# GpSimd normalises both batches' probabilities in cross-attention, and its weight rests move behind the next step's normalisations

## The chip, the cores and the metric

The kernel runs on the eight cores of one Trainium2 chip. Each core has five engines that run their own instruction streams and meet at semaphores: TensorE (PE, with its weight loads as PEld), VectorE (DVE), ScalarE (ACT), GpSimd (POOL) and SyncE (SP, which issues most of the DMAs). The batch of 32 is cut into eight parts of four sequences, one per core, and the cores don't talk to each other. The metric is the device time of the slowest core in microseconds.

## The reference

One layer of a perceiver-like model on `x` (32, 64, 256) with a context (32, 128, 256), in float32. Three parts follow one another, each behind a layer norm and added to `x`: cross-attention, a selective scan, and a block with causal self-attention and a mixture of experts. The change lies in the first:

```python
q = rms_norm(x @ wq) ; k = rms_norm(x @ wk) ; k_ctx = rms_norm(ctx @ wk_ctx)      # 16 query heads, 4 key heads of 128
q, k = rope(q), rope(k)
scores = q @ concat(k_ctx, k).T / sqrt(128) + causal mask on the own keys
probs  = softmax(scores)                                                         # 128 + 64 keys
x = x + (probs @ concat(v_ctx, v)) @ wo
```

## The kernel before

A core holds four sequences of 64 tokens as two tiles of 128 tokens (two batches each). Cross-attention runs in eight steps; a step is one group of four query heads with one key head (`g`) on one token tile (`t`), in the order of `XA_ORDER` (L287): groups 0 and 1 on tile 0, then on tile 1, then groups 2 and 3 likewise. So steps 0 to 7, with step 5 the last of tile 0 (`TILE0_LAST`). The order of every engine is written out by hand; each engine takes its instructions strictly in order and stops at the first semaphore that isn't there.

Every float32 product is made of three products of a rounded high part and a low rest. A weight piece lands by DMA, ScalarE rounds it (`Weights.round`, L110), and the rest raw minus high is formed by VectorE or GpSimd (`Weights.rest`, L115, a TENSOR_TENSOR of 128x1024 with both inputs in SBUF). `XA_SPLITS` (L292) says which pieces fall to step s: the first list is rounded early in the step and its rest goes to VectorE, the second is rounded at the step's end and its rest goes to GpSimd:

```python
XA_SPLITS = [([4], [5]), ([6, 7], [8]), ([9], [10]), ([11], [12]), ([13], [14]), ([15], [16]), ([17], [18]), ([], [])]
```

So VectorE has two rests in step 1 and one in the others.

A step s, by engine:

- TensorE (`run`, L850): the query projection of step s + 2; `p_turn(s, 0)` (L837, transposes of batch 0's probabilities, which needs `pr_full[0]`); the context projection of step s + 2; `p_turn(s, 1)`; `q_turn(s + 1)` (L808); the value products of batch 0 (L847, L848); `k_turn(s + 1)` (L815, L817); those of batch 1; the key/value projection of step s + 2; the scores of step s + 1 (L828); the output product. The banks T are two and taken in turns: `q_turn` waits until ScalarE has copied batch 0's turned probabilities (L482), `k_turn` until VectorE has copied batch 1's (L619). Steps 6 and 7 have no projections of a step s + 2.
- ScalarE (`run`, L470): the exponentials of both batches (L457), the normalisation of batch 1 (L463, two halves), the rounding of the first list, the copy of batch 0's turned probabilities, squares and roots for step s + 2, the copy of the queries, the high part of the output, the rounding of the second list.
- VectorE (`run`, L604): the reciprocals of both row sums (`inverse`, L586), the rope of the queries (L552 to L555), the rests of the first list (L115), the copy of batch 1's turned probabilities (L619), the context keys, the copy of the keys (L582), the low part of the output (L629), the rope and values of step s + 2, the maxima (L591). In step 4 `skip_diagonals` (L601) follows; in step 6 the moments of tile 0 for the scan (L177, L180) stand ahead of the rest, and `first.normalise` (L196) behind L619.
- GpSimd (L726): `normalise(s, 0)` (L719), in steps 0 to 2 a DMA issue (L730), in step 6 `first.deviation` (L190, L192), then `norms(s + 2)` (L704, L699, L712, L699: the sum of the two rope parts and the scaling, for queries and then for keys), then the rest of the second list.

In step 6 TensorE turns the normalised tile 0 for the scan (`first.turn`, L201) between `k_turn` and the value products of batch 1; in step 7 it projects it (L214, L217) ahead of the turns. Behind step 7 a barrier closes the stage.

Of the kernel before, what the change touches and what calls it, by code (L numbers as in the profile page):

```python
# [19 lines left out]
ACT = mybir.ActivationFunctionType  # L20
# [41 lines left out]
class Kit:  # L62
# [5 lines left out]
    def sb(self, name, shape, dt=F32):  # L68
        return self.ctx.enter_context(self.nc.sbuf_tensor(f"{self.tag}_{name}", shape, dt))
# [7 lines left out]
    def sems(self, name, n=2):  # L77
        return [self.sem(f"{name}{j}") for j in range(n)]
# [213 lines left out]
XA_SPLITS = [([4], [5]), ([6, 7], [8]), ([9], [10]), ([11], [12]), ([13], [14]), ([15], [16]), ([17], [18]), ([], [])]  # L292
# [6 lines left out]
def cross_attention(nc, X, xd, d, w, tables, first):  # L299
# [6 lines left out]
    with ExitStack() as ctx:  # L306
# [19 lines left out]
        PR = [sb(f"PR{b}", [P, 2, KEYS]) for b in range(2)]  # L326
        nmax, rsum, rinv = ([sb(f"{n}{b}", [P, 2]) for b in range(2)] for n in ("nmax", "rsum", "rinv"))
# [14 lines left out]
        S_full, nmax_full, exp_full, rinv_full, pr_full, pv_done = (  # L342
            sems(n) for n in ("S_full", "nmax_full", "exp_full", "rinv_full", "pr_full", "pv_done"))
# [58 lines left out]
        def _(act):  # L402
# [54 lines left out]
                    act.activation(PR[b][:, pair, :], S[b][:, pair, :], ACT.Exp, bias=nmax[b][:, pair:pair + 1],  # L457
                                   accum_out=rsum[b][:, pair:pair + 1]).then_inc(exp_full[b], 1)

            def normalise(s, b):  # L460
                act.wait_ge(rinv_full[b], s + 1)
                for pair in range(2):
                    done = act.activation(PR[b][:, pair, :], PR[b][:, pair, :], ACT.Copy, scale=rinv[b][:, pair:pair + 1])  # L463
                done.then_inc(pr_full[b], 1)

            def context_split(t):
                act.wait_ge(ctx_in[t], 16)
                act.activation(CT[:, HI, :, CT_TILE[t]], ctx_raw[:, :, CT_TILE[t]], ACT.Copy).then_inc(ct_hi, 1)

            def run(s):  # L470
                exps(s, 0)
                exps(s, 1)
                normalise(s, 1)
                for j in XA_SPLITS[s][0]:
                    w.round(act, j)
                if s == TILE0_LAST + 2:
                    first.low_rank(act, scan_banks[1])
                bank, n = t_use["p", s, 0]
                act.wait_ge(T_full[bank], n + 1)
                if s:  # L480
                    act.wait_ge(pv_done[0], s)
                act.activation(PT[0][:], T[bank][:, :].rearrange("p (a n) -> p a n", a=2), ACT.Copy).then_inc(T_read[bank], 1)  # L482
                if s + 2 < XA_STEPS:
                    project_q(s + 2)
                    project_context(s + 2)
                if s + 1 < XA_STEPS:
                    q_copy(s + 1)
                if s == TILE0_LAST + 2:
                    first.magnitude(act, scan_banks[0])
                    first.exponential(act)  # L490
                act.wait_ge(pv_done[1], s + 1)
                if s:
                    act.wait_ge(wo_done, s)
                act.activation(OT[:, HI].rearrange("p h (b l) -> p b h l", b=2),
                               PO[:, :, :].rearrange("p b (h l) -> p b h l", h=REP), ACT.Copy).then_inc(ot_hi, 1)
                if s + 2 < XA_STEPS:
                    project_kv(s + 2)
                if s == TILE0_LAST + 1:
                    first.keep(act, scan_banks[0])
                for j in XA_SPLITS[s][1]:  # L500
                    w.round(act, j)
# [17 lines left out]
            for s in range(XA_STEPS):  # L519
                run(s)  # L520
# [157 lines left out]
        @block.gpsimd  # L678
        def _(pool):
            pool.memset(lneps[:], LN_EPS)  # L680
            pool.memset(eps[:], RMS_EPS)
            pool.memset(mhalf[:], -0.5).then_inc(var_full, 1)
            pool.wait_ge(var_full, 1)

            def deviation(t):

                pool.wait_ge(mv_full, t + 1)
                pool.tensor_tensor(rstd[:, t:t + 1], mv[:, t, 1:2], lneps[:], ALU.add).then_inc(dev_full, 1)
                pool.wait_ge(dev_full, t + 1)
                pool.tensor_tensor(rstd[:, t:t + 1], rstd[:, t:t + 1], mhalf[:, 0:1], ALU.pow).then_inc(rstd_full, 1)  # L690

            deviation(0)
            pool.dma_start(ident_r[:], d["ident"]).then_inc(mask_in, 16)
            pool.dma_start(mask_r[:], d["xmask"]).then_inc(mask_in, 16)

            def norms(s):

                def scaled(heads):
                    return pool.tensor_tensor(qn[s % 2][:, heads, :], t1[s % 2][:, heads, :],  # L699
                                              rs[s % 2][:, heads, None].broadcast_to([P, heads.stop - heads.start, HD]), ALU.mult)  # L700

                bank_q, n_q = j_use["q", s]
                pool.wait_ge(J_dve[bank_q], n_q + 1)
                pool.tensor_tensor(t1[s % 2][:, 0:4, :], t1[s % 2][:, 0:4, :], t2[s % 2][:, 0:4, :], ALU.add).then_inc(t_sum, 1)  # L704
                pool.wait_ge(rs_full, 2 * s + 1)
                pool.wait_ge(t_sum, 2 * s + 1)
                if s >= 2:
                    before = t_use["k", s - 2]
                    pool.wait_ge(T_full[before[0]], before[1] + 1)
                scaled(slice(0, 4)).then_inc(qn_full, 1)  # L710
                pool.wait_ge(rope_full, s + 1)
                pool.tensor_tensor(t1[s % 2][:, 4, :], t1[s % 2][:, 4, :], t2[s % 2][:, 4, :], ALU.add).then_inc(t_sum, 1)  # L712
                pool.wait_ge(rs_full, 2 * s + 2)
                pool.wait_ge(t_sum, 2 * s + 2)
                scaled(slice(4, 7)).then_inc(qn_full, 1)

            def normalise(s, b):
                pool.wait_ge(rinv_full[b], s + 1)
                pool.tensor_tensor(PR[b][:], PR[b][:], rinv[b][:, :, None].broadcast_to([P, 2, KEYS]), ALU.mult).then_inc(pr_full[b], 1)  # L719

            first.constants(pool)
            w.rest(pool, 1)
            norms(0)
            deviation(1)
            norms(1)
            for s in range(XA_STEPS):  # L726
                normalise(s, 0)
                if s < len(CONVERTED_TABLES):
                    table, source = CONVERTED_TABLES[s]
                    pool.dma_start(tables[table][:], d[source]).then_inc(tables["converted_in"], 16)  # L730
                if s == TILE0_LAST + 1:
                    first.deviation(pool)
                if s + 2 < XA_STEPS:
                    norms(s + 2)
                for j in XA_SPLITS[s][1]:
                    w.rest(pool, j)

        @block.tensor
        def _(pe):
# [1013 lines left out]
```

## Time and profile before

| | |
|---|---|
| time, median of 3 runs (lowest, highest) | 302.38 us (301.52, 302.41) |
| time of the profiled execution | 301.73 us |
| its span on the slowest core (core 2) | 299.7 us (cores: 296.7 to 299.7) |
| granted TensorE clock, mean of the cores | 0.983 to 0.994 |
| busy: PE, PEld | 87%, 78% |
| busy: DVE, ACT, POOL | 61%, 63%, 48% |
| cross-attention, from the start to the barrier | 0 to about 117.8 us |

A row of a timeline gives the start in microseconds from the span's start, the duration, the engine, the line of the kernel, what is written and read with its shape, and in brackets how long the engine sat idle before it and whose work it waited for. Neighbouring instructions of one kind are one row with a count. The durations of instructions that follow each other overlap a little. The granted clock is a share of 2.4 GHz: 1.00 is 2.4 GHz, 0.50 is 1.2 GHz.

### The profile page before, as it was taken

The page shows a single profiled execution, that of the slowest core. Times are in us where ns is not written, and L with a number is a line of the kernel's source. Part 1 is how long each engine was busy: PE and PEld are TensorE (multiplying, and loading weights), DVE is VectorE, ACT ScalarE, POOL GpSimd, SP SyncE. Part 2 cuts the span into 40 slices and gives each one's busy share as a digit, 9 for nine tenths or more (in the row PEclk, how much of TensorE's full clock was granted, in tenths as well). Part 3 has the DMA queues.
Part 4 walks back from the last instruction along what each step waited for, and adds up shares of the span by engine and source line. Part 5 has one row for each costly group of instructions (what it writes and reads, how often), then busy time and mean ns, then how long its engine had stood idle before and what let it go on. Part 6 is the DMA issues. An engine that isn't in the chain of part 4 may idle for free. (4 is left out here: it accounts for less than half of the span.)

```text
span 299.7 us, 5536 instructions; the slowest of 8 cores (296.7 to 299.7 us)
## 1 busy us (share of the span) xinstructions
PE 261.1 (87%) x1902; PEld 234.3 (78%) x1902; DVE 182.2 (61%) x417; ACT 187.8 (63%) x595; POOL 145.0 (48%) x152
## 2 busy tenths in 40 slices
PE   5587988889879696888967999999998799999994
PEld 4476967879769585454547899999997689999993
DVE  3677876666697526688984444434443446776762
ACT  3467997787778475798912466555544476566631
POOL 3387595585674441134410376776556034344342
PEclk9869999999999799999999999999999999999999
DMA  5997962620272021100000203432334415563001
GB/s 143 318 328 259 153 173 72 191 76 0 70 209 73 0 71 37 36 2 0 0 0 3 70 2 79 120 81 93 105 107 137 129 54 163 167 190 116 2 1 35
DMA packets 9883, 28.96 MB, mean 97 GB/s; under 512 B 1184, under 2 KB 2592, under 8 KB 9632
## 3 DMA queue, kind: packets, MB, share of 16 engines
q1 hardware_dynamic: 9024, 26.16, 28.5%
q0 software_dynamic: 688, 2.39, 4.0%
q8 instruction: 15, 0.25, 0.3%
q14 instruction: 12, 0.10, 0.1%
q10 hardware_dynamic: 144, 0.07, 0.1%
HBM read 29.13 MB, written 0.26 MB: 98 GB/s over the span
## 5 line engine op out<-in xcount | busy, mean ns | idle before, releaser
L115 POOL TENSOR_TENSOR w_low<-w_raw,w_high 128x1024 fp32r<-128x1024 f32 (+1 forms) x23 | 51.4, 2234 | 14.7 <-ACT w_high L110 13.6
L110 ACT ACTIVATE w_high<-w_raw 128x1024 fp32r<-128x1024 f32 (+1 forms) x53 | 50.1, 947 | 5.4 <-DMA w_raw<-w_attn_dram 5.4
L1581 POOL TENSOR_TENSOR me_HH<-me_hw,me_HH 128x256 fp32r<-128x256 f32 x25 | 22.2, 888 | 38.1 <-ACT me_HH L1487 38.0
L115 DVE TENSOR_TENSOR w_low<-w_raw,w_high 128x768 fp32r<-128x768 f32 (+1 forms) x30 | 34.1, 1138 | 4.3 <-ACT w_high L110 4.2
L126 PE MATMUL sa_J<-sa_HT,w_high 128*128 128x256 f32 x128 | 24.7, 291 | 0.9 <-DVE sa_HT L1285 0.9
L1319 POOL TENSOR_TENSOR sa_PR<-sa_PR,sa_rinv 128x256 f32<-128x256 f32 x16 | 9.8, 613 | 30.2 <-DVE sa_rinv L1262 30.2
L1037 DVE TENSOR_TENSOR_SCAN ss_state<-ss_decay,ss_BX 128x512 f32<-128x512 f32 x16 | 19.4, 1215 | 5.0 <-ACT ss_decay L994 4.5
L126 PE MATMUL me_ACC<-w_high,me_HH 128*128 128x256 f32 x100 | 22.2, 285 | 0.2
L1487 ACT ACTIVATE me_HH<-me_hw 128x256 fp32r<-128x256 f32 x25 | 10.5, 418 | 18.1 <-DVE me_hw L1552 17.7
L126 PE MATMUL xa_J<-w_high,xa_XT 128*128 128x256 f32 (+1 forms) x60 | 19.6, 379 | 1.5 <-DVE xa_XT L544 0.9
L1063 POOL TENSOR_TENSOR ss_cs<-ss_cy 128x256 f32<-128x256 f32 x14 | 10.2, 725 | 21.9 <-DVE ss_cy L1024 21.8
L126 PEld LDWEIGHTS sa_J<-sa_HT,w_high 128*128 128x128 f32 x128 | 19.5, 189 | 1.1 <-DVE sa_HT L1285 1.1
L1209 ACT ACTIVATE sa_PR<-sa_S,sa_nmax 128x128 f32<-128x128 f32 x32 | 11.5, 363 | 14.1 <-DVE sa_nmax L1257 14.1
L994 ACT ACTIVATE ss_decay<-si_dt,A 128x126 f32<-128x126 f32 x64 | 19.3, 385 | 0.0
L126 PE MATMUL me_G<-me_HT,w_high 128*128 128x256 f32 x100 | 18.8, 281 | 0.4 <-ACT me_sg L1481 0.4
L126 PE MATMUL me_U<-me_HT,w_high 128*128 128x256 f32 x100 | 18.7, 279 | 0.0
L837 PE MATMUL xa_T<-ident,xa_PR 128*128 128x128 f32 x64 | 9.7, 279 | 9.7 <-POOL xa_PR L719 9.7
L1552 DVE TENSOR_TENSOR me_hw<-me_C,me_hu 128x256 f32<-128x256 f32 x22 | 9.3, 425 | 14.4 <-PE me_C L1610 14.3
L126 PE MATMUL sa_J<-sa_HT,w_low 128*128 128x256 f32 x64 | 17.9, 280 | 0.0
L126 PEld LDWEIGHTS me_ACC<-w_high,me_HH 128*128 128x128 f32 x100 | 16.9, 188 | 1.0 <-POOL me_HH L1581 0.5
L704 POOL TENSOR_TENSOR xa_t<-xa_t 128x512 f32<-128x512 f32 x8 | 16.2, 2019 | 3.1 <-DVE xa_t L555 3.0
L699 POOL TENSOR_TENSOR xa_qn<-xa_t,xa_rs 128x512 f32<-128x512 f32 (+1 forms) x16 | 15.2, 948 | 4.9 <-ACT xa_rs L429 3.3
(256 smaller groups left out, 852.4 us busy)
## 6 DMA issues: line engine op xcount, KB each, us to landing
w_raw<-w_attn_dram SPq DMA_DIRECT2D x28, 512.0 KB, 6.0
w_raw<-w_moe_dram SPq DMA_DIRECT2D x25, 384.0 KB, 3.8
sel_e<-sel_e_dram POOLq DMA_DIRECT2D x1, 1408.0 KB, 7.8
sel_bc<-sel_bc_dram POOLq DMA_DIRECT2D x1, 768.0 KB, 10.3
xa_ctx_raw<-ctxT_dram SPq DMA_DIRECT2D x2, 256.0 KB, 9.1
plain<-plain_dram SPq DMA_DIRECT2D x1, 324.0 KB, 17.1
X<-x_dram SPq DMA_DIRECT2D x2, 128.0 KB, 6.4
xa_tab<-rope_norm_dram SPq DMA_DIRECT2D x1, 256.0 KB, 7.8
```

Source lines behind the costliest of these rows:

```text
L110: act.activation(self.part(HI, j), self.raw(j), ACT.Copy).then_inc(self.rounded, 1)
L115: engine.tensor_tensor(self.part(LO, j), self.raw(j), self.part(HI, j), ALU.subtract).then_inc(self.ready(j)[0], 1)
L126: last = pe.matmul(out, lhs(a), rhs(b), start=start and (a, b) == THREE[0], stop=stop and (a, b) == THREE[-1], **kw)
L699: return pool.tensor_tensor(qn[s % 2][:, heads, :], t1[s % 2][:, heads, :], rs[s % 2][:, heads, None].broadcast_to([P, heads.stop - heads. ...
L704: pool.tensor_tensor(t1[s % 2][:, 0:4, :], t1[s % 2][:, 0:4, :], t2[s % 2][:, 0:4, :], ALU.add).then_inc(t_sum, 1)
L994: last = act.activation(decay[q % DECAY_RING][:, m, :, 1:], inputs[t].dt[:, half, :].rearrange("p (b l) -> p b l", l=LEN)[:, :, 1:], ACT.E ...
L1037: dve.tensor_tensor_scan(state[q % RING][:].rearrange("p m t -> p (m t)"), decay[q % DECAY_RING][:].rearrange("p m b l -> p (m b l)"), BX[ ...
L1063: pool.tensor_tensor(cs[q % RING][:], cy[q % RING][:, 0:2, :], cy[q % RING][:, 2:4, :], ALU.add).then_inc(cs_full, 1)
L1209: last = act.activation(PR[h % 2][:, t, :], S[h % 2][:, t * P:(t + 1) * P], ACT.Exp, bias=nmax[h % 2][:, t:t + 1], accum_out=rsum[h % 2][: ...
L1319: pool.tensor_tensor(PR[h % 2][:], PR[h % 2][:], rinv[h % 2][:, :, None].broadcast_to([P, NT, P]), ALU.mult).then_inc(pr_full, 1)
L1487: act.activation(HH[i % 2][:, HI], hw[i % 2][:], ACT.Copy).then_inc(hh_hi, 1)
L1581: pool.tensor_tensor(HH[i % 2][:, LO], hw[i % 2][:], HH[i % 2][:, HI], ALU.subtract).then_inc(hh_full, 1)
```

## The change

ScalarE no longer normalises batch 1; its `normalise` is gone, with its wait for the reciprocal. GpSimd normalises batch 1 right behind batch 0, by the same `normalise(s, b)` (L717 to L719), one TENSOR_TENSOR of 128x384. The rests of GpSimd, formed at the end of step s behind `norms(s + 2)`, are now formed in step s + 1, behind both normalisations, the DMA issue and `first.deviation`, and ahead of `norms(s + 3)`.

```diff
@@ -457,12 +457,6 @@
                     act.activation(PR[b][:, pair, :], S[b][:, pair, :], ACT.Exp, bias=nmax[b][:, pair:pair + 1],
                                    accum_out=rsum[b][:, pair:pair + 1]).then_inc(exp_full[b], 1)
 
-            def normalise(s, b):
-                act.wait_ge(rinv_full[b], s + 1)
-                for pair in range(2):
-                    done = act.activation(PR[b][:, pair, :], PR[b][:, pair, :], ACT.Copy, scale=rinv[b][:, pair:pair + 1])
-                done.then_inc(pr_full[b], 1)
-
             def context_split(t):
                 act.wait_ge(ctx_in[t], 16)
                 act.activation(CT[:, HI, :, CT_TILE[t]], ctx_raw[:, :, CT_TILE[t]], ACT.Copy).then_inc(ct_hi, 1)
@@ -470,7 +464,6 @@
             def run(s):
                 exps(s, 0)
                 exps(s, 1)
-                normalise(s, 1)
                 for j in XA_SPLITS[s][0]:
                     w.round(act, j)
                 if s == TILE0_LAST + 2:
@@ -725,15 +718,17 @@
             norms(1)
             for s in range(XA_STEPS):
                 normalise(s, 0)
+                normalise(s, 1)
                 if s < len(CONVERTED_TABLES):
                     table, source = CONVERTED_TABLES[s]
                     pool.dma_start(tables[table][:], d[source]).then_inc(tables["converted_in"], 16)
                 if s == TILE0_LAST + 1:
                     first.deviation(pool)
+                if s:
+                    for j in XA_SPLITS[s - 1][1]:
+                        w.rest(pool, j)
                 if s + 2 < XA_STEPS:
                     norms(s + 2)
-                for j in XA_SPLITS[s][1]:
-                    w.rest(pool, j)
 
         @block.tensor
         def _(pe):
```

## Rows read from the trace of the kernel before

**Rows 1.** Waits, 26 to 118 us: waiter <- releaser: us in total, times, longest.

```profile
PE xa_T L837 <- POOL xa_PR L719: 9.7, 7, 2.6
```

**Rows 2.** Timeline, TensorE, steps 1 to 5: start, us, instruction, count [idle before <- releaser].

```profile
45.36 0.41 PE L815 MATMUL xa_T<-ident,xa_qn 128*128 128x128 f32 x2 [0.53 <-DVE xa_PT L619]
...
56.93 0.38 PE L815 MATMUL xa_T<-ident,xa_qn 128*128 128x128 f32 x2
...
64.81 0.66 PE L837 MATMUL xa_T<-ident,xa_PR 128*128 128x128 f32 x4 [1.26 <-POOL xa_PR L719]
...
68.48 0.38 PE L815 MATMUL xa_T<-ident,xa_qn 128*128 128x128 f32 x2
...
80.01 0.38 PE L815 MATMUL xa_T<-ident,xa_qn 128*128 128x128 f32 x2
...
92.03 0.38 PE L815 MATMUL xa_T<-ident,xa_qn 128*128 128x128 f32 x2
```

**Rows 3.** Timeline, ScalarE, step 3.

```profile
63.17 0.80 ACT L463 ACTIVATE xa_PR<-xa_PR,xa_rinv 128x192 f32<-128x192 f32 x2 [0.23 <-DVE xa_rinv L586]
```

**Rows 4.** Timeline, VectorE, steps 1 and 3.

```profile
38.37 0.17 DVE L586 RECIPROCAL xa_rinv<-xa_rsum 128x2 f32<-128x2 f32 x1 [0.52 <-ACT xa_PR L457]
...
62.17 0.17 DVE L586 RECIPROCAL xa_rinv<-xa_rsum 128x2 f32<-128x2 f32 x1 [0.51 <-ACT xa_PR L457]
...
62.97 0.17 DVE L586 RECIPROCAL xa_rinv<-xa_rsum 128x2 f32<-128x2 f32 x1 [0.64 <-ACT xa_PR L457]
...
64.95 1.22 DVE L115 TENSOR_TENSOR w_low<-w_raw,w_high 128x1024 fp32r<-128x1024 f32 x1
...
67.38 0.69 DVE L619 COPY xa_PT<-xa_T 128x512 f32<-128x512 f32 x1 [1.20 <-PE xa_T L837]
```

**Rows 5.** Timeline, GpSimd, steps 2 and 3.

```profile
53.14 0.60 POOL L730 DMA_DIRECT2D sel_e<-sel_e_dram  x1
...
61.57 2.40 POOL L115 TENSOR_TENSOR w_low<-w_raw,w_high 128x1024 fp32r<-128x1024 f32 x1
...
63.93 0.82 POOL L719 TENSOR_TENSOR xa_PR<-xa_PR,xa_rinv 128x384 f32<-128x384 f32 x1
```

**Rows 6.** Timeline, GpSimd, before step 0 and in step 1.

```profile
12.57 2.37 POOL L115 TENSOR_TENSOR w_low<-w_raw,w_high 128x1024 fp32r<-128x1024 f32 x1 [6.42 <-ACT w_high L110]
...
14.90 2.26 POOL L704 TENSOR_TENSOR xa_t<-xa_t 128x512 f32<-128x512 f32 x1
...
41.51 2.02 POOL L704 TENSOR_TENSOR xa_t<-xa_t 128x512 f32<-128x512 f32 x1
```

**Rows 7.** Timeline, VectorE, before step 0, in step 1 and in step 4.

```profile
14.21 1.82 DVE L115 TENSOR_TENSOR w_low<-w_raw,w_high 128x1024 fp32r<-128x1024 f32 x1 [0.97 <-ACT w_high L110]
...
41.16 3.46 DVE L115 TENSOR_TENSOR w_low<-w_raw,w_high 128x1024 fp32r<-128x1024 f32 x2
...
44.54 0.68 DVE L619 COPY xa_PT<-xa_T 128x512 f32<-128x512 f32 x1
...
84.65 2.68 DVE L601 TENSOR_SCALAR diag<-ident,plain 128x128 f32<-128x128 f32 x2
```

**Rows 8.** Timeline, TensorE, before step 0, in steps 6 and 7.

```profile
12.63 1.71 PE L800 MATMUL xa_J<-w_high,xa_CT 128*128 128x256 f32 x8 [2.38 <-ACT w_high L110]
...
99.86 1.10 PE L837 MATMUL xa_T<-ident,xa_PR 128*128 128x128 f32 x8 [2.60 <-POOL xa_PR L719]
...
104.09 0.63 PE L201 MATMUL xa_J<-ident,si_xn 128*128 128x128 f32 x2
...
111.02 1.10 PE L837 MATMUL xa_T<-ident,xa_PR 128*128 128x128 f32 x8 [0.43 <-POOL xa_PR L719]
```

**Rows 9.** Timeline, VectorE and GpSimd, step 6.

```profile
99.07 0.18 DVE L180 BATCH_NORM_AGGREGATE si_mv<-si_stats 128x2 f32<-128x6 f32 x1
...
100.03 0.56 POOL L192 TENSOR_TENSOR si_rstd<-si_rstd,si_mhalf 128x1 f32<-128x1 f32 x1
```

**Rows 10.** Windows: stretch, length, busy us of PE, PEld, DVE, ACT, POOL, granted clock, DMA.

```profile
103.00:104.00 1.00, 1.00 (x5) 0.78 (x4) 0.00 (x0) 0.00 (x0) 0.00 (x0) 0.50 0.00 0
```

## The prediction

> **What bounds the kernel now.** I read the waits of cross-attention first (26 to 118 us). TensorE is the engine that every step of it runs through, and its dearest wait is for GpSimd's normalised probabilities: 9.7 us in 7 waits [rows 1]. The timeline of TensorE places them at the turn of batch 0's probabilities (`p_turn(s, 0)`, L837); step 3 has 1.26 us of idle time in front of it, steps 1, 2 and 4 about as much, step 5 more, step 6 2.60 and step 7 0.43 [rows 2, 8]. The timeline of GpSimd gives the reason: the weight rest of step s stands in front of the normalisation of step s + 1. In step 3 the reciprocals are ready at 62.17 + 0.17 = 62.34 [rows 4], and GpSimd does a weight rest from 61.57 to 63.97 before it normalises at 63.93 [rows 5]. So the removed wait is real: about 1.6 us on GpSimd, of which TensorE sees 1.26.
>
> The same rows show what is late next. VectorE ends its own weight rest at 64.95 + 1.22 = 66.17 and then waits 1.20 us for TensorE before it copies batch 1's turned probabilities (L619) at 67.38 [rows 4]. That copy frees the bank that `k_turn(s + 1)` (L815) fills, and TensorE takes `k_turn` 0.82 us after the copy starts (44.54 to 45.36) [rows 2, 7]. In step 1, where VectorE has two rests, `k_turn` already waits 0.53 us for it [rows 2].
>
> **The change, part by part.** *ScalarE* loses two half normalisations, 0.80 us, and the 0.23 us wait for the second reciprocal, so 1.03 us per step [rows 3]. What follows them (the rounding of a weight piece, the copy of batch 0's probabilities) has to wait for TensorE's turn or has slack, so I cost this at nothing by itself.
>
> *GpSimd* takes batch 1's normalisation: one more instruction of 0.82 us [rows 5] right behind the first, since its reciprocal comes 0.80 us after batch 0's [rows 4]. TensorE wants it only after the context product, so it is hidden. GpSimd has the room: 2 × 0.82 + 2.4 + the norms fit in a step of 11.5 us.
>
> *The moved rest* now starts 2 × 0.82 us after the reciprocal, in steps 1 and 2 after a DMA issue of 0.60 us too [rows 5]. There it meets VectorE's own weight rest, and the two don't run beside each other. Rows for exactly this pair: GpSimd's rest runs 12.57 to 14.94 [rows 6], VectorE's begins at 14.21 and ends at 16.03, that is 1.09 us after GpSimd's end [rows 7], nearly its whole length after it. GpSimd's next instruction, queued behind its rest, took 2.26 us (1.13 us after VectorE's end): the one that had waited got in first [rows 6]. Two TENSOR_SCALAR of 128x128 on VectorE (`skip_diagonals`), issued beside a rest of GpSimd, took 2.68 us [rows 7]. In step 3 the rest would run from 62.34 + 0.06 + 1.64 = 64.04 to 66.42, and VectorE's begins at 64.95: it is held. The copy then starts at 66.42 + 1.01 (as 43.53 to 44.54 [rows 6, 7]), 67.43, no earlier than before. This puts the removed wait back at `k_turn`.
>
> *By steps.* The reciprocal ends 5.41 us after the previous `k_turn` (56.93 to 62.34) [rows 2, 4]; I keep that. From it to the next `k_turn`: 0.06 (hand-over, estimate from 62.34 to its users) + 1.64 + 2.38 + 1.01 + 0.82 = 5.91. A step is then 11.32 us, with the DMA issue 11.92. Before, the steps from `k_turn` to `k_turn` are 11.57, 11.55, 11.53 and 12.02 [rows 2]. Step 2 becomes +0.35, step 3 -0.23, step 4 -0.21, step 5 -0.70 (its 12.02 came from the held TENSOR_SCALARs, which delay the reciprocal and will meet no rest any more): together -0.79.
>
> Step 1 has two rests on VectorE, one after the other at 41.16, with GpSimd's L704 let in between them (41.51 to 43.53, then 1.09 to the second one's end) [rows 6, 7]. Reciprocal at 38.54 [rows 4]; rest on GpSimd from 38.54 + 0.06 + 1.64 + 0.60 = 40.84 to 43.2; first VectorE rest to 44.3; L704 to 45.4; second to 46.5; copy at 46.4; `k_turn` at 47.25 against 45.36: +1.9. If VectorE's second rest followed its first at once, it would be `k_turn` at 46.15, +0.8. I take +1.9, because L704 got in between in the same place before.
>
> *TensorE's clock in step 1.* TensorE would be ready for `k_turn` at 45.36 - 0.53 - 1.26 = 43.6 [rows 2] and would pause 3.6 us. Pauses of 1.26 had the full clock behind them; the two long ones, 2.38 and 2.60 us [rows 8], were followed by stretches at 1.2 GHz: three windows of 1 us at 0.50 begin at 102, of which one is shown [rows 10]. Such a stretch costs up to 1.6 us where TensorE sets the pace; from `k_turn` to the key/value product it does, during the scores VectorE does. Bounds 0 and 1.6; I take 1.1.
>
> *Step 6* has no later projections. Batch 0's turn comes 1.5 us earlier, but `first.deviation` (L190, L192) now stands in front of the moved rest, and VectorE's `first.normalise`, a TENSOR_SCALAR, needs its result. Moments end at 99.25 [rows 9]; VectorE's rest, which ScalarE now releases earlier, takes 1.22 and holds the deviation to 100.4; its second instruction takes 0.56 [rows 9], so that with the small first one it ends at about 101.05 (estimate); GpSimd goes on to its rest at once (rows overlap by 0.04, 61.57 + 2.40 to 63.93 [rows 5]), VectorE hears of the result 0.03 to 0.06 later and is held to 103.4. The turn of its output (L201) then comes at 103.65, against 104.09 [rows 8]: -0.44. Whether the slow clock lies before or behind it moves this from 0 to -1.0; I take -0.5.
>
> *Step 7* loses its wait of 0.43 us [rows 8]; the first projection for the scan then sets the turn. No rest of VectorE is there. Step 0 has no wait to lose.
>
> **Sum.** +1.9 + 1.1 - 0.79 - 0.5 - 0.43 = +1.28 us. The profiled execution took 301.73 us (span 299.7); +1.28 gives 303.0. The median of the runs is 302.38, 0.65 above, and I predict from it: 303.7. Everything behind cross-attention starts at a barrier and moves with it. With the bounds of the clock and of step 6 the forecast's own range is 302.1 to 304.7.
>
> **The rule that speaks against the change.** The Trainium skill, page "SBUF — State Buffer", section "Who interferes with whom", states that a VectorE instruction with two SBUF inputs and a GpSimd instruction that reads SBUF exclude each other for a whole instruction, and that the one issued first goes first. The trace agrees (1.09 us after the other's end, in rows 6 and 7). By its issue order L704 would go between the two rests of step 1, which is the +1.9 taken; by the opposite order the sum would be +0.2.
>
> **Rivals.** *A, step 6 goes to VectorE.* If the TENSOR_SCALAR gets in ahead of GpSimd's rest, L201 comes at about 101.6 instead of 103.65: 2.0 us less, 301.6. For it: the two are 0.1 us apart; against: GpSimd needs no signal to go on. Decides if VectorE's start comes before GpSimd's. *B, step 1 is short.* VectorE's second rest follows the first: 1.1 less, 302.6. Against it stands the row of 41.51. *C, the slow clock lasts.* If the stretch behind step 1's pause reaches the end of step 2's scores, these are late too: 1.1 more, 304.8. For it: the pause is the longest of all. *D, the rests don't hold each other up*, or GpSimd's starts after VectorE's. Then VectorE keeps its place, steps 2 to 4 gain 1.25 each, step 5 1.7, step 1 1.0, step 6 about 2, step 7 0.43: -8.9, 293.5. Against it stand all rows of the two groups on the collision; for it, that the two starts are 0.3 us apart in steps 1 and 2 (0.9 in the others).
>
> **Chances.** Forecast 0.47, A 0.17, B 0.14, C 0.12, D 0.10. About 0.3% (0.9 us) is what a measurement can tell from no change. Faster: D, just under half of A, a third of B, little of the forecast: 0.26. Slower: C and two thirds of the forecast: 0.43. Same: 0.31. The range takes in A with its clock bound and C: 300.5 to 304.9, and leaves out D and the outer ends of A and C.
>
> **What would show it.** In the profile after, the wait in front of L837 for GpSimd is gone in steps 1 to 5 and `k_turn` (L815) waits for VectorE's L619 instead, about 1 us in steps 3 to 5 and over 3 us in step 1; VectorE's rests of those steps take 2 us or more instead of 1.22; L704 behind them is late by a rest; step 6 shows a TENSOR_SCALAR si_xn of over 2 us. Wrong if VectorE's rests still take 1.22 us, if `k_turn` has no idle time before it, or if the clock is full after step 1.

## The result and the profile after

The changed kernel takes 308.58 us (median of 4 runs, 307.75 to 309.21), the kernel before 302.39 (4 runs beside it, 301.52 to 303.1). The ratio of the two times is 1.0205, 95% interval 1.0182 to 1.0228: slower by 6.2 us, where 1.3 were forecast. A ratio below is likewise a time over that of the kernel before, run beside it. The profiled execution took 308.29 us, its span on core 0, the slowest, 306.2 us (cores: 303.4 to 306.2). In some executions, whatever the kernel, several cores show a mean granted clock of only 0.8 to 0.92; where no run of an experiment was free of that, its *clear span* stands for its time: the mean span of all cores with a mean clock above 0.955 in all its runs. It is 305.1 us for the changed kernel (32 spans) and 298.2 to 299.1 for the kernel before on the four chips used (12 to 52 spans each), some 3.5 us below the time of a run (308.58 - 305.1).

| | before | after |
|---|---|---|
| busy DVE, ACT, POOL (us) | 182.2, 187.8, 145.0 | 190.2, 182.3, 153.0 |
| mean rest (L115) on VectorE | 1138 ns | 1428 ns |

VectorE has gained 8.0 us of busy time and not one instruction (417 in both): it is held inside instructions. The line numbers have moved: `k_turn` is now L810, `p_turn` L832, VectorE's copy of batch 1's turned probabilities L612, its reciprocals L579, and on GpSimd the normalisation is L712, the DMA issue L724 and the sum behind the rest L697 (L704 before).

The waits of the changed kernel, 26 to 125 us (waiter <- releaser: us in total, times, longest), which answer to [rows 1]:

```profile
POOL xa_PR L712 <- DVE xa_rinv L579: 11.9, 9, 5.7
...
PE xa_T L810 <- DVE xa_PT L612: 10.1, 5, 4.9
```

GpSimd now waits for the reciprocals, as it should. TensorE's 9.7 us in front of `p_turn` have become 10.1 us in front of `k_turn`. The timeline of TensorE shows where; it answers to [rows 2, 8]:

```profile
48.53 0.66 PE L810 MATMUL xa_T<-ident,xa_qn 128*128 128x128 f32 x2 [4.86 <-DVE xa_PT L612]
...
63.35 0.48 PE L810 MATMUL xa_T<-ident,xa_qn 128*128 128x128 f32 x2 [2.27 <-DVE xa_PT L612]
...
76.14 0.41 PE L810 MATMUL xa_T<-ident,xa_qn 128*128 128x128 f32 x2 [0.89 <-DVE xa_PT L612]
...
87.47 0.41 PE L810 MATMUL xa_T<-ident,xa_qn 128*128 128x128 f32 x2 [1.06 <-DVE xa_PT L612]
...
98.79 0.41 PE L810 MATMUL xa_T<-ident,xa_qn 128*128 128x128 f32 x2 [1.05 <-DVE xa_PT L612]
...
110.44 0.41 PE L201 MATMUL xa_J<-ident,si_xn 128*128 128x128 f32 x2 [2.00 <-DVE si_xn L196]
...
117.95 1.07 PE L832 MATMUL xa_T<-ident,xa_PR 128*128 128x128 f32 x8
```

About 1 us of waiting in steps 3 to 5, and 4.86 and 2.27 in steps 1 and 2. VectorE's timeline, against [rows 4, 7]:

```profile
38.67 0.17 DVE L579 RECIPROCAL xa_rinv<-xa_rsum 128x2 f32<-128x2 f32 x1 [0.51 <-ACT xa_PR L457]
...
41.37 6.42 DVE L115 TENSOR_TENSOR w_low<-w_raw,w_high 128x1024 fp32r<-128x1024 f32 x2
...
55.45 0.17 DVE L579 RECIPROCAL xa_rinv<-xa_rsum 128x2 f32<-128x2 f32 x1 [0.28 <-ACT xa_PR L457]
...
58.78 3.83 DVE L115 TENSOR_TENSOR w_low<-w_raw,w_high 128x1024 fp32r<-128x1024 f32 x1
...
70.09 0.17 DVE L579 RECIPROCAL xa_rinv<-xa_rsum 128x2 f32<-128x2 f32 x1 [0.52 <-ACT xa_PR L457]
...
72.95 2.45 DVE L115 TENSOR_TENSOR w_low<-w_raw,w_high 128x1024 fp32r<-128x1024 f32 x1
...
107.86 2.43 DVE L196 TENSOR_SCALAR si_xn<-X,si_mv,si_rstd 128x256 f32<-128x256 f32 x1
```

In step 3 the rest takes 2.45 us, 1.2 us of it held, as forecast. In step 2 the same instruction takes 3.83. GpSimd's timeline has the difference; it answers to [rows 5, 6]:

```profile
40.49 0.60 POOL L724 DMA_DIRECT2D smask_r<-smask_dram  x1
41.11 2.39 POOL L115 TENSOR_TENSOR w_low<-w_raw,w_high 128x1024 fp32r<-128x1024 f32 x1
43.43 1.28 POOL L697 TENSOR_TENSOR xa_t<-xa_t 128x512 f32<-128x512 f32 x1
...
57.27 0.60 POOL L724 DMA_DIRECT2D sel_e<-sel_e_dram  x1
57.89 2.40 POOL L115 TENSOR_TENSOR w_low<-w_raw,w_high 128x1024 fp32r<-128x1024 f32 x1
60.24 1.27 POOL L697 TENSOR_TENSOR xa_t<-xa_t 128x512 f32<-128x512 f32 x1
...
71.92 2.40 POOL L115 TENSOR_TENSOR w_low<-w_raw,w_high 128x1024 fp32r<-128x1024 f32 x1
74.26 2.26 POOL L697 TENSOR_TENSOR xa_t<-xa_t 128x512 f32<-128x512 f32 x1
```

In step 3 the sum L697 takes 2.26 us: it waits while VectorE's rest, issued 1.3 us before it, goes through. In steps 1 and 2 it takes 1.27 to 1.28: it ran at once, and VectorE, which had stood ready since 41.37 and 58.78, stayed out through a second instruction of GpSimd. What differs is the row above: a DMA issue stands directly in front of the rest.

The granted clock behind the pauses (windows of core 0: stretch, length, busy us of PE, PEld, DVE, ACT, POOL, clock, DMA), against [rows 10]:

```profile
47.00:48.00 1.00, 0.00 (x0) 0.00 (x0) 1.00 (x2) 0.00 (x0) 0.00 (x0) 0.50 0.00 0
...
56.00:57.00 1.00, 1.00 (x6) 0.82 (x5) 0.17 (x1) 1.00 (x3) 1.00 (x2) 1.00 0.00 0
64.00:65.00 1.00, 1.00 (x4) 0.82 (x3) 0.56 (x1) 0.00 (x0) 0.00 (x0) 0.50 0.00 0
...
112.00:113.00 1.00, 1.00 (x6) 1.00 (x5) 0.39 (x1) 1.00 (x3) 0.00 (x0) 0.50 0.00 0
```

TensorE runs at 1.2 GHz behind the pauses of steps 1 and 2, and again behind its 2.00 us pause in front of L201. From `k_turn` to the end of the next reciprocal it takes 55.45 + 0.17 - 48.53 = 7.09 us and 70.26 - 63.35 = 6.91, against 5.41 at full clock.

So my theory after the result: (1) a DMA issue directly in front of GpSimd's rest makes GpSimd keep out VectorE for two instructions (the double hold), which lengthens steps 1 and 2; (2) the longer pauses bring the slow clock. The rivals: the normalisation on GpSimd is itself what costs; the place of steps 1 and 2 (the two rests in a row, the traffic) holds VectorE, not the issue; the slow stretches cost nothing where other engines set the pace.

### The profile page after: what moved, and what is told of

The parts are those of the page before. It is cut to its first block and busy times, and to the rows that moved or that the text cites. A ratio compares the mean times of both kernels' runs of the same rounds, so it can differ in the third digit from the quotient of the medians.

```text
span 306.2 us, 5528 instructions; the slowest of 8 cores (303.4 to 306.2 us)
## 1 busy us (share of the span) xinstructions
PE 265.9 (87%) x1902; PEld 238.8 (78%) x1902; DVE 190.0 (62%) x417; ACT 182.7 (60%) x579; POOL 152.3 (50%) x160
## 5 line engine op out<-in xcount | busy, mean ns | idle before, releaser
L115 POOL TENSOR_TENSOR w_low<-w_raw,w_high 128x1024 fp32r<-128x1024 f32 (+1 forms) x23 | 51.3, 2232 | 6.5 <-ACT w_high L110 5.4
L115 DVE TENSOR_TENSOR w_low<-w_raw,w_high 128x768 fp32r<-128x768 f32 (+1 forms) x30 | 42.7, 1425 | 4.6 <-ACT w_high L110 4.6
L126 PE MATMUL xa_J<-w_high,xa_XT 128*128 128x256 f32 (+1 forms) x60 | 21.6, 410 | 1.3 <-DVE xa_XT L537 0.9
L712 POOL TENSOR_TENSOR xa_PR<-xa_PR,xa_rinv 128x384 f32<-128x384 f32 x16 | 13.1, 829 | 11.6 <-DVE xa_rinv L579 11.6
L692 POOL TENSOR_TENSOR xa_qn<-xa_t,xa_rs 128x512 f32<-128x512 f32 (+1 forms) x16 | 16.7, 1045 | 2.9 <-ACT xa_rs L429 0.8
L1252 DVE TENSOR_REDUCE sa_nmax<-sa_S 128x2 f32<-128x256 f32 x16 | 6.8, 425 | 17.6 <-PE sa_S L1346 17.6
```

The lines of the kernel that those rows point to most:

```text
L115: engine.tensor_tensor(self.part(LO, j), self.raw(j), self.part(HI, j), ALU.subtract).then_inc(self.ready(j)[0], 1)
L126: last = pe.matmul(out, lhs(a), rhs(b), start=start and (a, b) == THREE[0], stop=stop and (a, b) == THREE[-1], **kw)
```

## The experiments

A measure that needs no whole time is used beside the times: from the end of step 1's first reciprocal to the end of step 3's, two steps of the loop. It is 62.34 - 38.54 = 23.80 us before [rows 4] and 70.26 - 38.84 = 31.42 after, on core 0 (29.53 on core 7). Each kernel below is the changed one with the edit shown.

### Each half of the change alone

Only the normalisation moves (GpSimd's rests stay behind `norms(s + 2)`):

```diff
-                if s:
-                    for j in XA_SPLITS[s - 1][1]:
-                        w.rest(pool, j)
                 if s + 2 < XA_STEPS:
                     norms(s + 2)
+                for j in XA_SPLITS[s][1]:
+                    w.rest(pool, j)
```

> GpSimd normalises both batches, but its weight rests stay at the end of their own step, as in the kernel before. Theory (the moved rests collide with VectorE's rests): no collision here, the wait of 1.25 us in front of the turn of batch 0's probabilities is back in every step, VectorE's rests take 1.22 us in steps 2 to 4, and the time is that of the kernel before, 302.4, or up to 0.8 us more, since in steps 6 and 7 the second turn comes 0.3 to 0.4 us later behind the second normalisation. Rival (the second normalisation on GpSimd is itself the cost): near the changed kernel's 308.6.

Ratio 1.0056, interval 1.0032 to 1.0079: 1.7 us slower, where 0.8 at most was expected. On core 6 the two steps take 62.29 - 38.05 = 24.24 us, and TensorE's 1.24 to 1.26 us in front of `p_turn` are back; VectorE's rests of steps 2 to 4 take 1.74 to 1.77 us, where 1.22 was expected. The loss lies in step 6: from its `k_turn` (92.00) to L201 (105.72) 13.7 us against 12.06 before [rows 2, 8], where the second turn waits another 0.66 us.

Only the rests move (ScalarE keeps batch 1's normalisation):

```diff
                 normalise(s, 0)
-                normalise(s, 1)
```

> ScalarE keeps batch 1's normalisation, only the weight rests move, to behind batch 0's normalisation of the next step. Theory: each GpSimd rest starts 0.82 us sooner than in the changed kernel and still meets VectorE's rest; every k_turn comes 0.82 us sooner than there, the pauses are shorter (about 4.0 and 1.4 us in steps 1 and 2), and the time lies between 302 and 305. Rival (the normalisation is the cost): below 302.4, with no wait at k_turn.

The same kernel again:

> The rests behind the normalisations, with batch 1's normalisation left on ScalarE, once more, for a time. Theory (the meeting of the rests is the loss; without the second normalisation on GpSimd its rest begins and ends 0.8 us earlier, so that VectorE is held 0.8 us less in each step and the pauses are that much shorter): 300 to 303.5 us, 5 us or more below the changed kernel. Rival (moving the rests alone is the whole loss): 307 to 309 us.

The clear spans are 297.9 us (20 spans) and 298.4 (14): as before the change and 7 us below the changed kernel. With the 3.5 added that is 301.4 and 301.9: inside the 300 to 303.5 of the second theory, but 0.6 below the 302 to 305 of the first and so where its rival put the time. That rival's sign did not come, for `k_turn` still waits, 3.26 us in step 1 (core 2 of the second run). VectorE's rests, second run, core 2:

```profile
39.69 5.54 DVE L115 TENSOR_TENSOR w_low<-w_raw,w_high 128x1024 fp32r<-128x1024 f32 x2
...
54.04 3.55 DVE L115 TENSOR_TENSOR w_low<-w_raw,w_high 128x1024 fp32r<-128x1024 f32 x1
...
66.40 1.73 DVE L115 TENSOR_TENSOR w_low<-w_raw,w_high 128x1024 fp32r<-128x1024 f32 x1
```

Steps 1 and 2 are held here too (two steps: 63.78 - 37.07 = 26.71 us), but from step 3 on the rest takes 1.73 and a step 10.53 us (reciprocals at 63.61 and 74.14), 1.0 less than before; what the first steps lose, the later ones give back. The second normalisation puts 0.82 us in front of the rest in every step and turns 10.53 into 11.32. The halves cost 0 and 1.7 us alone and 6.2 together.

### The DMA issue

GpSimd's issue goes behind the normalisations `norms(s + 2)`, at the end of the step:

```diff
-                if s < len(CONVERTED_TABLES):
-                    table, source = CONVERTED_TABLES[s]
-                    pool.dma_start(tables[table][:], d[source]).then_inc(tables["converted_in"], 16)
...
                     norms(s + 2)
+                if s < len(CONVERTED_TABLES):
+                    table, source = CONVERTED_TABLES[s]
+                    pool.dma_start(tables[table][:], d[source]).then_inc(tables["converted_in"], 16)
```

> The changed kernel with GpSimd's DMA issue of steps 0 to 2 moved behind the norms. Theory (a DMA issue right ahead of the rest makes GpSimd keep the port through its next instruction too): in steps 1 and 2 VectorE now gets in behind the rest, as in steps 3 to 5, so GpSimd's sum behind the rest takes 2.2 us instead of 1.27, VectorE's rest of step 2 takes about 2.6 us instead of 3.8, step 2 has no pause over 1.2 us, and the time is 304 to 305. Rival (the double hold has nothing to do with the issue): the sum stays at 1.27 us in both steps, only the 0.6 us of the issue go, and the time is 306 to 308.

Run once more:

> The changed kernel with GpSimd's DMA issue behind the normalisations instead of in front of the weight rest, once more, for a time. Theory (GpSimd keeps the port for two instructions only where a DMA issue stands directly in front): VectorE's rest of step 2 takes 1.9 instead of 3.8 us, its two rests of step 1 4.8 instead of 6.4 us, the pauses in front of k_turn shrink by as much, step 2's slow stretch is gone: 302 to 304.5 us. Rival (the holding comes from the steps, not from the issue): 308 to 309 us.

Clear spans 299.1 us (26) and 298.4 (24), 6.0 and 6.7 below the changed kernel and beside those of the kernel before (301.9 to 302.6 with the 3.5, where 304 to 305 and then 302 to 304.5 was expected). The second run, core 2:

```profile
44.85 0.41 PE L810 MATMUL xa_T<-ident,xa_qn 128*128 128x128 f32 x2 [3.26 <-DVE xa_PT L612]
...
56.17 0.41 PE L810 MATMUL xa_T<-ident,xa_qn 128*128 128x128 f32 x2 [1.05 <-DVE xa_PT L612]
```

```profile
39.28 4.81 DVE L115 TENSOR_TENSOR w_low<-w_raw,w_high 128x1024 fp32r<-128x1024 f32 x2
...
52.81 2.61 DVE L115 TENSOR_TENSOR w_low<-w_raw,w_high 128x1024 fp32r<-128x1024 f32 x1
```

```profile
54.30 2.25 POOL L697 TENSOR_TENSOR xa_t<-xa_t 128x512 f32<-128x512 f32 x1
...
60.82 0.60 POOL L731 DMA_DIRECT2D sel_e<-sel_e_dram  x1
...
63.27 2.38 POOL L115 TENSOR_TENSOR w_low<-w_raw,w_high 128x1024 fp32r<-128x1024 f32 x1
65.62 2.25 POOL L697 TENSOR_TENSOR xa_t<-xa_t 128x512 f32<-128x512 f32 x1
```

L697 waits its turn in steps 1 and 2 as well, VectorE's rests take 4.81 (two) and 2.61, and the two steps last 61.61 - 36.76 = 24.85 us. From the reciprocal to `k_turn` step 2 takes 56.17 - 50.29 = 5.88, the forecast's 5.91 without the issue, and step 1 takes 44.85 - 36.76 = 8.09, where the forecast's 8.71 (47.25 - 38.54) less 0.60 is 8.11. On this core the clock was full behind the 3.26 us pause (5.44 us to the next reciprocal); on the other clear cores of the two runs it was not, and there the two steps last 25.75 to 26.96 us, still 2.6 us or more below the 29.53 to 31.42 of the changed kernel's cores.

The rows of step 3 bear on another rival, the transfer itself. It lands 6.7 us after its issue, at about 67.5, so GpSimd's own DMA of 1408 KB is under way all through GpSimd's rest, and VectorE still gets in (L697 takes 2.25). Two normalisations stand between that issue and the rest.

The probe turns it round: a DMA of 64 KB is added in front of the rest, from GpSimd in step 3 and from ScalarE's queue in step 4 (the new tile and its waits are left out here).

```diff
+                if s == 4:
+                    act.dma_start(tables["spare"][:, 1, :], d["smask"]).then_inc(tables["spare_in"], 16)
...
+                if s == 3:
+                    pool.dma_start(tables["spare"][:, 0, :], d["smask"]).then_inc(tables["converted_in"], 16)
```

> The changed kernel with two DMAs of 64 KB added, into a tile that nothing reads: in step 3 from GpSimd right ahead of its weight rest, in step 4 from ScalarE's queue behind the exponentials. Theory (the issue on GpSimd): step 3 now shows the double hold, GpSimd's sum 1.27 us and VectorE's rest 3.7 us or more; step 4 is as in the changed kernel, sum 2.25 and VectorE's rest 2.6 us; the time is 1 to 3 us above the changed kernel. Rival 1 (traffic of a DMA in flight): step 4 shows it too. Rival 2 (steps 1 and 2 differ for another reason): neither step changes.

GpSimd and VectorE in steps 3 and 4 (the sum is L699 here):

```profile
69.59 0.60 POOL L728 DMA_DIRECT2D spare<-smask_dram  x1
70.21 2.40 POOL L115 TENSOR_TENSOR w_low<-w_raw,w_high 128x1024 fp32r<-128x1024 f32 x1
72.54 1.29 POOL L699 TENSOR_TENSOR xa_t<-xa_t 128x512 f32<-128x512 f32 x1
...
83.03 2.38 POOL L115 TENSOR_TENSOR w_low<-w_raw,w_high 128x1024 fp32r<-128x1024 f32 x1
85.38 2.25 POOL L699 TENSOR_TENSOR xa_t<-xa_t 128x512 f32<-128x512 f32 x1
```

```profile
71.28 3.64 DVE L115 TENSOR_TENSOR w_low<-w_raw,w_high 128x1024 fp32r<-128x1024 f32 x1
...
84.71 1.80 DVE L115 TENSOR_TENSOR w_low<-w_raw,w_high 128x1024 fp32r<-128x1024 f32 x1
```

Step 3, free in the changed kernel, is now held (3.64 us, L699 1.29) on all eight cores, and step 4 with the other queue is not. Step 4 alone does not rule out the transfer: ScalarE's was issued at 80.77 and landed 1.7 us later, at about 82.5, ahead of GpSimd's rest at 83.03. Taken together with the transfer under way in step 3 of the run above, what is left is GpSimd's issue directly in front of the rest, and neither the transfer nor the step. The run has no clear span, so the 1 to 3 us forecast for its time stay open.

Last, the three issues go to the front of GpSimd's program:

```diff
             pool.dma_start(mask_r[:], d["xmask"]).then_inc(mask_in, 16)
+            for table, source in CONVERTED_TABLES:
+                pool.dma_start(tables[table][:], d[source]).then_inc(tables["converted_in"], 16)
```

> The changed kernel, with GpSimd's three DMA issues of the converted tables at the front of its program, where it loads the masks, instead of in steps 0 to 2 of cross-attention; no other queue or instruction moves. Theory (the issue directly in front of GpSimd's rest is what makes it keep the port for its next instruction as well): L697 takes 2.25 us in steps 1 and 2 too, VectorE's rest of step 2 takes about 2.6 and its two of step 1 about 4.8 us, k_turn waits 3.3 and 1.0 us, steps 1 and 2 are 1.6 and 1.2 to 2.9 us shorter (the upper end where the slow stretch behind step 2's wait goes too): 302 to 305 us, about what the kernel before takes. Rival (steps 1 and 2 hold VectorE for another reason, such as their place or the two rests in a row): rests of 6.4 and 3.8 us again, 307.5 to 309 us.

The rows came out (rests of 4.83 and 2.50 us on core 6, two steps 68.77 - 42.55 = 26.22), the time did not: the clear span is 305.9 us (14 spans), with the 3.5 added 309.4, which is by the rival's 307.5 to 309. Step 1 begins 3.6 to 8.1 us later than on the same core of the changed kernel (core 6: reciprocal ends at 42.55 against 38.94). On the four clear cores that is 6.1 us on the mean, where the two steps gain 4.6. The DMA issues of core 3's first 34 us show a reason, first in this kernel, then in the changed one (count, KB each, median us from issue to landing):

```profile
w_raw<-w_attn_dram SPq DMA_DIRECT2D x12, 512.0 KB, 22.0
sel_e<-sel_e_dram POOLq DMA_DIRECT2D x1, 1408.0 KB, 18.9
```

```profile
w_raw<-w_attn_dram SPq DMA_DIRECT2D x13, 512.0 KB, 12.8
```

The tables, sel_e alone 1408 KB, are now under way together with the weights of the first steps, which take 9 us longer to land. The run bears out the rows of the theory and not its time; it shows what a transfer can cost that is moved ahead of others.

### The clock

Matmuls of the identity, into a bank that is overwritten afterwards, fill the pauses in front of `k_turn` in steps 1 and 2, first 32 and 14 of them:

```diff
+                if s in (1, 2):
+                    pause = refill(pe, j_use["kv", s + 2], J_act, J_dve)
+                    keep_warm(pe, J[pause], ident, {1: 32, 2: 14}[s])
```

> As the changed kernel, but TensorE multiplies zeros' worth of idle work (the identity by itself, into a bank that is overwritten afterwards) in front of k_turn in steps 1 and 2: 32 and 14 matmuls. Nothing of the result is touched. Theory (of the 6.2 us, 1.5 to 1.7 in each of steps 1 and 2 are the 1.2 GHz stretch behind the long pause): no stretch at a granted clock of 0.50 behind k_turn in these two steps, k_turn to the next reciprocal 5.4 us again instead of 7.1 and 6.9, 305 to 306 us. Rival (the stretch costs nothing where VectorE and ScalarE set the pace): 308 to 309 us.

308.74 us, ratio 1.0216 (1.0196 to 1.0236): no gain. The clock is full behind both pauses (core 0), and from `k_turn` (49.10 and 62.31) to the end of the next reciprocal (54.52 and 67.73) it is 5.42 us both times. But the 32 end 2.1 us after the copy that `k_turn` waits for (46.16 + 0.82 = 46.98 against 49.10): the filler ate what it saved. With 22 and 13:

> As the changed kernel, with idle matmuls in front of k_turn in steps 1 and 2 (22 and 13, each 0.223 us as measured in the run with 32 and 14, where the 32 ended 2.1 us after the copy that k_turn waits for). Now they end with that copy. Theory (the slow stretch behind the pause of step 1 costs 1.3 to 1.7 us, that behind step 2's up to 1.5): k_turn of step 1 no later than in the changed kernel, from it to the next reciprocal's end 5.4 instead of 7.1 us, 1.3 to 3.0 us less than the changed kernel: 305.5 to 307.3. Rival (the clock is not the cause, or what it gives is lost behind): 308 to 309 us.

Clear span 301.6 us (22 spans), 3.5 below the changed kernel's, where 1.3 to 3.0 less was expected. On core 4 the clock behind both pauses is full:

```profile
47.00:48.00 1.00, 1.00 (x7) 0.94 (x7) 0.63 (x2) 0.00 (x0) 0.00 (x0) 1.00 0.00 0
...
60.00:61.00 1.00, 1.00 (x8) 0.83 (x7) 0.63 (x3) 0.00 (x0) 0.30 (x1) 1.00 0.00 0
```

`k_turn` stands at 47.01 and 60.15, 9.70 us behind step 1's reciprocal as in the changed kernel (9.69), and the reciprocals end 5.44 behind each: 1.65 and 1.47 us less than on core 0 of the changed kernel. The two steps take 65.59 - 37.31 = 28.28. So the slow stretches are worth 3.1 us together on core 0, and 2.6 on the mean of the changed kernel's eight cores, whose stretches differ. Another 0.5 us of the 3.5 lies ahead of them: on the mean of the cores step 1 begins that much earlier in this run.

### Other places for the rest and the copy

VectorE copies batch 1's turned probabilities ahead of its rests:

```diff
-                for j in XA_SPLITS[s][0]:
-                    w.rest(dve, j)
                 bank, n = t_use["p", s, 1]
...
+                for j in XA_SPLITS[s][0]:
+                    w.rest(dve, j)
```

> As the changed kernel, but VectorE copies batch 1's turned probabilities ahead of its own weight rests instead of behind them. Theory (k_turn is late only because that copy stands behind the held rest): k_turn waits under 0.5 us in steps 1 to 5, VectorE's rests are still held by GpSimd's (2 us or more each), what they delay now is the copy of the keys behind them; 300 to 304 us. Rival (the meeting itself costs the same wherever it stands, since the key copy feeds the scores as directly): 306 to 309 us.

299.52 us, ratio 0.9909 (0.9889 to 0.9928): 0.9% faster than the kernel before and a little below the 300 to 304 expected. `k_turn` waits no more, but in step 1 the held rests now stand in front of the copy of the keys:

```profile
42.63 4.79 DVE L115 TENSOR_TENSOR w_low<-w_raw,w_high 128x1024 fp32r<-128x1024 f32 x2
...
47.68 0.54 DVE L575 COPY xa_KT<-xa_T 128x384 f32<-128x384 f32 x1
```

GpSimd's rest goes between the query half and the key half of the next step's normalisations (`norms` is cut into `norms_q` and `norms_k`), where VectorE is done with its own:

```diff
+                if s + 2 < XA_STEPS:
+                    norms_q(s + 2)
+                if s == TILE0_LAST + 1:
+                    pool.wait_ge(first.xn_full, 1)
                 if s:
                     for j in XA_SPLITS[s - 1][1]:
                         w.rest(pool, j)
                 if s + 2 < XA_STEPS:
-                    norms(s + 2)
+                    norms_k(s + 2)
```

> As the changed kernel, but GpSimd's weight rest stands between the query half and the key half of the next step's normalisations (in step 6 behind the result of first.normalise, in step 7 behind the probabilities). Theory (the whole loss is the meeting of the two engines' rests behind the reciprocals, and the clock that falls in the pauses so made): the rest of GpSimd comes over 3 us later, VectorE's rest takes 1.2 to 1.9 us again, TensorE's k_turn waits under 0.3 us in steps 2 to 5, the wait for GpSimd in front of the turn of the probabilities stays away, and the steps last what TensorE needs: 1.2 us less than before the change in steps 2 to 4, 1.7 in step 5, about 2 in step 6, 0.43 in step 7. Worked out: 294 to 297 us. Rival (taking batch 1's normalisation and so the whole chain from GpSimd's reciprocal to the copy is itself what makes it slower, or the key half that now comes later becomes the new wait): 301 to 306 us, with idle time of VectorE or TensorE in front of the rotated keys.

**293.16 us, ratio 0.97 (0.9672 to 0.9728)**: 3% faster than the kernel before, and 0.8 us below the 294 to 297 expected. VectorE, GpSimd and TensorE of the slowest core:

```profile
62.86 1.22 DVE L115 TENSOR_TENSOR w_low<-w_raw,w_high 128x1024 fp32r<-128x1024 f32 x1
```

```profile
55.25 1.04 POOL L690 TENSOR_TENSOR xa_qn<-xa_t,xa_rs 128x512 f32<-128x512 f32 x1
56.25 2.38 POOL L115 TENSOR_TENSOR w_low<-w_raw,w_high 128x1024 fp32r<-128x1024 f32 x1
58.57 0.48 POOL L706 TENSOR_TENSOR xa_t<-xa_t 128x128 f32<-128x128 f32 x1
```

```profile
54.92 0.38 PE L819 MATMUL xa_T<-ident,xa_qn 128*128 128x128 f32 x2
...
64.99 0.38 PE L819 MATMUL xa_T<-ident,xa_qn 128*128 128x128 f32 x2
```

VectorE's rest takes 1.22 us and a step 64.99 - 54.92 = 10.07, in which TensorE has no idle time: the loop is bound by TensorE. The DMA issue still stands in front, but a sum follows it instead of a rest, and the two steps take 60.33 - 38.09 = 22.24 us. With ScalarE keeping batch 1's normalisation in this version:

```diff
                 normalise(s, 0)
-                normalise(s, 1)
```

> As the run with GpSimd's rest between the halves of the normalisations, but ScalarE keeps batch 1's normalisation of the probabilities. Theory (who normalises batch 1 matters little, the place of the rest is all): within 1 us of that run, 294 to 298 us. Rival (with the rest out of the way the normalisation on ScalarE is worth its 1.03 us per step): 3 us or more from it, to either side.

294.31 us, ratio 0.9738 (0.9701 to 0.9776): 1.15 us more than with GpSimd's, just over the theory's 1 us and far from the rival's 3; the two intervals overlap. The place of the rest is what counts. And with VectorE's copy ahead of its rests in it (the edit of the copy shown above):

> The run with GpSimd's rest between the halves of the normalisations, with VectorE's copy of batch 1's turned probabilities ahead of its rests too. Theory (the last wait for that copy, 1.87 us in step 1 behind two rests, is all that is left of it): k_turn of step 1 no longer waits, its step is 1.9 us shorter, the others stay at 10.1: 291 to 292 us. Rival (the rests behind the copy delay the copy of the keys by as much, or they meet GpSimd's rest there): 293 us or more.

293.93 us, ratio 0.9731 (0.9699 to 0.9763): no gain. The 1.87 us that `k_turn` waited in step 1 are gone, but from there to the next reciprocal it is now 6.80 us instead of 5.44, since the rests delay the keys' copy; the two steps take 21.94, 0.3 less. The time is the rival's, 293 or more.

## Why the prediction was wrong

The sign was right and the size was not: +1.3 forecast, +6.2 measured. By its own terms, on the profiled executions (core 2 before, core 0 after):

| term | forecast | measured |
|---|---|---|
| step 1, reciprocal to `k_turn` | +1.9 | 9.69 - 6.82 = +2.87 |
| slow clock behind step 1 | +1.1 | 7.09 - 5.41 = +1.68 |
| step 2, reciprocal to `k_turn` | +0.35 | 7.73 - (11.57 - 5.41) = +1.57 |
| slow clock behind step 2 | 0 | 6.91 - 5.41 = +1.50 |
| step 3, reciprocal to `k_turn` | -0.23 | 5.88 - 6.14 = -0.26 |
| step 4 | -0.21 | 11.33 - 11.53 = -0.20 |
| step 5 | -0.70 | 11.32 - 12.02 = -0.70 |
| step 6 to L201 | -0.5 | 11.65 - 12.06 = -0.41 |
| L201 to step 7's turn | -0.43 | 7.51 - 6.93 = +0.58 |
| sum | +1.28 | +6.63 |

The profiled executions differ by 308.29 - 301.73 = 6.56. The table begins at step 1's first reciprocal, which itself ends 0.30 us later (38.84 against 38.54). Of the 5.35 us that the forecast lacks, the longer holds of steps 1 and 2 are 0.97 and 1.22, the slow clock behind them 0.58 and 1.50, and L201 to step 7's turn 1.01.

- **What held.** The wait for GpSimd turned into one for VectorE's copy, the rests meet, and steps 3 to 6 came out within 0.1 us, si_xn at 2.43 us included. Rival A was out, by a hair that the prediction had foreseen: in step 6 GpSimd's rest starts at 107.81 and VectorE's TENSOR_SCALAR at 107.86, and on the other cores GpSimd is 0.05 to 0.06 us ahead as well. B was out too: GpSimd's L692 (44.85) got in between VectorE's two rests of step 1.
- **The step that failed** is "the one that had waited got in first", as applied to steps 1 and 2: GpSimd's rest "to 43.2; first VectorE rest to 44.3". VectorE's first rest ended at 45.81, 6.97 us behind the reciprocal instead of 5.76. The step came from [rows 6], where no DMA issue stands directly in front of the rest. I had added the issue's 0.60 us and looked at no more. With the issue moved behind, steps 1 and 2 came out at the forecast's 8.11 and 5.91 within 0.03 us, and the clear spans at those of the kernel before; with an issue put into step 3, that step was held too. That is shown. Why an issue does this is not.
- **The clock.** The direction was right; it was counted once, at 1.1 us. It came behind step 2 as well, from a pause of its own, and behind L201, where 7.51 us stand against 5.84 with the clock full (the version with the rest in between, L201 at 94.76, turn at 100.60). The first two are worth 3.1 us on core 0 by the fitted filler. C did not come as described: the stretch of step 1 did not last (the clock at 56 is 1.00), a new one came, at 1.50 us where C had 1.1. As for L201, the kernel before has a slow stretch there too, on both sides of it (0.50 in the windows from 102 to 105, L201 at 104.09); after the change it lies wholly behind. The prediction weighed that for step 6 and charged step 7 nothing. This part was not tried apart.
- **The gain that was there** went where D had put it: with the two rests apart a step is 10.07 us, and 293.16 us is beside D's 293.5. That the two are so close is partly luck: step 1 gave 0.1 us from the reciprocal to `k_turn` (44.79 - 38.09 = 6.70 against 6.82) where D had 1.0, and steps 2 to 4 gave 1.4 to 1.5 each where it had 1.25. D did not occur in the change as made.

The page "SBUF — State Buffer" of the Trainium skill, section "Who interferes with whom", has the shared ports go for a whole instruction to the engine that issues first. Steps 3 to 5 agree (L697 at 2.26 us); steps 1 and 2 do not, where VectorE stood ready 2.06 us ahead of L697 (41.37 and 43.43) and was passed. Here the measurement decides.

## What to carry to other kernels

Moving a long instruction costs what it meets at its new place: list what the neighbouring engine runs at that time, and take the rows for the pair with the same instruction directly in front, a DMA issue above all. Where a step leaves two places for such work, the one in which the other engine has nothing to share decides the sign (here 9 us gained against 6 lost). A pause in front of TensorE is priced with the slow stretch that can follow it, once per pause, and a filler must end with the wait that it covers.

## What the runs showed of the hardware

- GpSimd's DMA issue (0.60 us) directly in front of a 2.4 us TENSOR_TENSOR made GpSimd go on to its next TENSOR_TENSOR (1.25 to 1.29 us) while VectorE's two-input instruction, issued up to 2 us before that, waited. Without an issue directly in front, VectorE got in between (the next one then took 2.24 to 2.28 us where VectorE had been held), also with a 1408 KB transfer of GpSimd's own under way. Issues of a 64 KB and of a 1408 KB transfer did the same (steps 1 and 2).
- Equal pauses do not always bring the slow clock. Behind 2.27 us core 0 of the changed kernel ran at 0.50 (window at 64); behind 2.76 us in the same step core 7 needed 67.48 - 62.05 = 5.43 us from `k_turn` to the reciprocal, its full-clock time. Behind 3.26 us, in the second run with the issue moved behind, core 2 needed 5.44 and core 3 needed 6.90. What decides between them is open.
